# Two scans in a row on VectorE, and one GpSimd multiplication per group of states

## What was changed

VectorE issues both scans of a group directly after one another, and the drive of the next group follows them instead of standing between them. GpSimd waits for both scans of a group and multiplies all four states in one instruction, so its counter rises by one per group and not by two; the waits on it are renumbered. In ScalarE's order, the first decays of a group move from 0.65 to 0.70 of a group ahead of it, the second ones from 0.02 behind its start to 0.40 ahead of it.

```diff
@@ rows of C, in the DMA queue @@
-                        wait(hc_done, i * 32 + r * 16 + 4 * g - 4)
+                        wait(hc_done, i * UNITS + r * 8 + 2 * g - 2)
@@ weigh, on GpSimd @@
-                    for k in range(2):
-                        pool.wait_ge(scan_done, i * 32 + 2 * un + k + 3)
-                        if c == 0 and k == 0:
-                            pool.wait_ge(crow_loaded[g % 2], 16 * (i * 4 + 2 * r + g // 2 + 1))
-                        hs = h[:, un % NB, 2 * k:2 * k + 2, :]
-                        pool.tensor_tensor(hs, hs, crow[:, g % 2, 2 * k:2 * k + 2, :], ALU.mult).then_inc(hc_done, 1)
+                    pool.wait_ge(scan_done, i * 32 + 2 * un + 4)
+                    if c == 0:
+                        pool.wait_ge(crow_loaded[g % 2], 16 * (i * 4 + 2 * r + g // 2 + 1))
+                    hs = h[:, un % NB]
+                    pool.tensor_tensor(hs, hs, crow[:, g % 2], ALU.mult).then_inc(hc_done, 1)
@@ turn, on ScalarE @@
-                    steps_ += [(e // 2 - 0.65 if e % 2 == 0 else e // 2 + 0.02, "decays", e) for e in range(2, 34)]
+                    steps_ += [(e // 2 - 0.7 if e % 2 == 0 else e // 2 - 0.4, "decays", e) for e in range(2, 34)]
@@ total, on TensorE; halve, on VectorE @@
-                        pe.wait_ge(hc_done, i * 32 + 2 * un + 2)
+                        pe.wait_ge(hc_done, i * UNITS + un + 1)
-                    dve.wait_ge(hc_done, i * 32 + 2 * un + 2)
+                    dve.wait_ge(hc_done, i * UNITS + un + 1)
@@ turn, on VectorE @@
                         scan(i, s, 0)
+                        scan(i, s, 1)
                         if s + 1 < UNITS:
                             drive(i, s + 1)
                         elif has_next:
                             drive(i + 1, 0)
-                        scan(i, s, 1)
                         if s >= 1 and s - 1 in PRE:
                             halve(i, s - 1)
```

## What the kernel has to compute

```python
dA = jnp.exp(jnp.einsum('bdl,dn->lbdn', delta, A))
dBu = jnp.einsum('bdl,bnl,bdl->lbdn', delta, Bm, x)

def step(h, ab):
    h = ab[0] * h + ab[1]
    return (h, h)
_, hs = lax.scan(step, jnp.zeros_like(dA[0]), (dA, dBu))
y = jnp.einsum('lbdn,bnl->bdl', hs, Cm) + Dp[None, :, None] * x
```

## Baseline

| | |
|---|---|
| time, median of 3 | 2916.98 us (2909.63 to 2917.1) |
| profiled execution, its own time | 2915.28 us |
| its span | 2913.6 us |
| mean granted TensorE clock | 0.869 |
| TensorE matmul busy | 2236.1 us (77%) |
| VectorE busy | 2151.5 us (74%) |
| ScalarE busy | 1205.8 us (41%) |
| GpSimd busy | 1102.2 us (38%) |

### Its profile

The page is one execution under the profiler, slowest core; times in us unless marked ns, Lnnn a source line. Parts: engine busy times, 40 slices in busy tenths (PEclk is TensorE's granted clock), DMA queues, the critical chain, the costliest instruction groups (busy, mean ns, idle before and its releaser), DMA issues. The chain is left out here.

```text
span 2913.6 us, 27960 instructions
## 1 busy us (share of the span) xinstructions
PE 2236.1 (77%) x9417; PEld 1368.6 (47%) x9417; DVE 2151.5 (74%) x2098; ACT 1205.8 (41%) x2033; POOL 1102.2 (38%) x549
## 2 busy tenths in 40 slices
PE   3606789798797978979788786118899899998997
PEld 2304533233332333323333232016788778877886
DVE  6600088989899897998979989575685686766855
ACT  1003356455464545545455453244333433343332
POOL 0072068768577685775857757000000000000000
PEclk7857889899898999989989898558899899998998
DMA  6012233223232232322223231520000000000000
GB/s 246 0 29 88 92 111 125 110 87 121 81 116 107 90 121 68 129 96 100 107 81 116 92 112 49 133 89 12 1 19 4 14 18 0 18 18 0 14 12 4
DMA packets 110231, 206.21 MB, mean 71 GB/s; under 512 B 10488, under 2 KB 87475, under 8 KB 93152
## 3 DMA queue, kind: packets, MB, share of 16 engines
q1 hardware_dynamic: 104288, 195.90, 18.9%
q0 software_dynamic: 5888, 9.61, 1.7%
HBM read 181.72 MB, written 27.26 MB: 72 GB/s over the span
## 5 line engine op out<-in xcount | busy, mean ns | idle before, releaser
L394 POOL TENSOR_TENSOR m_h<-m_h,m_crow 128x1024 f32<-128x1024 f32 x256 | 765.5, 3003 | 408.0 <-DVE m_h L706 402.7
L706 DVE TENSOR_TENSOR_SCAN m_h<-m_dA,m_h 128x1024 f32<-128x1024 f32 x256 | 579.7, 2278 | 141.7 <-ACT m_dA L492 140.2
L638 PE MATMUL m_psY<-m_h,mc_ident 128*128 128x512 f32 x768 | 384.8, 640 | 106.1 <-DVE m_h L712 99.0
L492 ACT ACTIVATE m_dA<-m_delta,m_negA 128x510 f32<-128x510 f32 x512 | 328.5, 678 | 264.9 <-DVE m_h L706 263.9
L607 PE MATMUL m_psF<-m_G,mc_wf 128*128 128x512 f32 x640 | 319.3, 648 | 38.9 <-ACT m_Z L503 38.9
L699 DVE TENSOR_TENSOR m_h<-m_brow,m_dx 128x2048 f32<-128x2048 f32 x128 | 324.3, 2534 | 7.6 <-PE m_psY L638 7.5
L638 PEld LDWEIGHTS m_psY<-m_h,mc_ident 128*128 128x128 f32 x768 | 153.3, 204 | 321.5 <-issue 182.6
L1445 PE MATMUL a_bank<-a_XT,a_M 128*128 128x128 f32 x1536 | 208.6, 289 | 47.5 <-DVE a_XT L1770 46.8
L607 PEld LDWEIGHTS m_psF<-m_G,mc_wf 128*128 128x128 f32 x640 | 127.9, 206 | 218.2 <-issue 166.1
L1445 PEld LDWEIGHTS a_bank<-a_XT,a_M 128*128 128x128 f32 x1536 | 193.6, 202 | 67.5 <-DVE a_XT L1770 50.9
L1620 ACT ACTIVATE a_QT<-a_bank 128x256 f32<-128x256 f32 x192 | 74.4, 388 | 348.7 <-PE a_bank L1445 348.7
(11 more groups left out here) (314 smaller groups left out, 3351.7 us busy)
## 6 DMA issues: line engine op xcount, KB each, us to landing
m_brow<-bc_scratch SPq DMA_DIRECT2D x64, 1024.0 KB, 4.7
m_crow<-bc_scratch SPq DMA_DIRECT2D x64, 1024.0 KB, 4.5
cr_convw<-in_convw SPq DMA_DIRECT2D x1, 5120.0 KB, 22.7
e_w<-in_w SPq DMA_DIRECT2D x16, 256.0 KB, 2.8
slots_scratch<-r_zeros SPq DMA_DIRECT2D x1, 2560.0 KB, 9.5
e_xs<-slots_scratch SPq DMA_DIRECT2D x8, 320.0 KB, 4.8
rows_scratch<-e_ys POOLq DMA_DIRECT2D x8, 320.0 KB, 4.7
xrows<-in_x SPq DMA_DIRECT2D x4, 512.0 KB, 5.1
```

The costliest lines, as they stand in the source:

```text
L394: pool.tensor_tensor(hs, hs, crow[:, g % 2, 2 * k:2 * k + 2, :], ALU.mult).then_inc(hc_done, 1)
L492: ins = act.activation(dA[:, e % 2, n, :, 1:], dr, ACT.Exp, scale=negA[:, r, k:k + 1])
L638: mm = pe.matmul(psY[:, c, :], lhsT=ident[:], rhs=turned(h[:, un % NB, n, :]), start=False, stop=un >= 14 and n == last - 1)
L706: dve.tensor_tensor_scan(hq, dA[:, k].rearrange("p n s l -> p (n s l)"), hq, 0.0, ALU.mult, ALU.add).then_inc(scan_done, 1)
```

## On the chip

Run time went up by 2.3%.

The changed kernel took 2982.03 us at the median (2977.37 to 2988.62), against 2916.35 us (2909.63 to 2917.1) for the kernel before, measured beside it: a ratio of 1.0232, 95% interval 1.021 to 1.0253. It is slower by 2.3%. The profiled execution's span is 2978.6 us against 2913.6, 65.0 us more.

The account below looks back on a forecast made before the run. The prediction placed the effect in the state-space stage, where VectorE has the most work. From 2917 us it took 80 off for additions, added 80 for input products and took 56 off for decays: 2861 us, range 2780 to 2955.

Parts of the forecast that it names:

- contention of VectorE with GpSimd: State-space stage: VectorE and GpSimd wait for one another, about 137 us lost at 64 halving additions; predicted net change nothing.
- Halving additions, 80 us back: VectorE's halving additions behind odd groups' input products meet less GpSimd contention: 60% of 137 us, 80 us, taken back.
- Later multiplications running into the input product, 80 us charged: GpSimd's multiplication, about 4.64 us, barely fits under two scans, 4.56 us; late ones delay VectorE's next input product: 80 us lost.
- Earlier decays, 56 us back: ScalarE's second decays move ahead 0.42 of a group, needed about a quarter earlier: 40% of scans' 140 us wait, 56 us, saved.
- The way to the other side, 3021 us: GpSimd keeps hold through consecutive multiplications; every second VectorE input product waits 4.64 us, 297 us in all, giving about 3021 us.

## Afterwards

### Why the prediction was wrong

It forecast 2861 us, in a range of 2780 to 2955; the kernel took 2982.03 us, 2.3% slower than before. Its sum let the contention of VectorE with GpSimd come out at nothing: 80 us back at the halving additions (the additions of VectorE that halve TensorE's work for every second group), 80 us lost at the input products (the drives). It took another 56 us back for earlier decays.

The main cause: one GpSimd multiplication of 4.35 us now becomes ready just as VectorE goes through two instructions in a row that read two tensors each, the input product and, in every second group, the halving addition. GpSimd waits out the first and is served ahead of the second, which waits for the whole multiplication. This met 45 of the 64 halving additions. The halving additions rose from a median of 1.200 to 5.519 us and from 207.6 to 275.8 us in all, 68.2 us where VectorE's whole busy time rose by 69.1 and the span by 65.0. With the multiplication cut into two instructions and all else kept, the addition was let in after the first (3.362 us) and the kernel took 2915.33 us, 0.9998 of the time before. With the long multiplication kept, but begun only when the addition was done, additions took 1.281 us and the kernel 2892.39 us.

The terms of the sum, one by one:

- **Halving additions, 80 us back: the step that failed, with its sign wrong.** The reason given was that GpSimd's gathers lie between an even group's multiplication and the odd group's, so the addition behind the odd group's scans would find GpSimd busy with them. In the trace the last gather ends at 507.19 us and the odd group's scans at 508.62: GpSimd has been free for 1.4 us and asks for access 0.17 us after the input product has begun. GpSimd was free at that point in 27 of the 32 odd groups that gathers precede. Busy with other work of its own, it did leave 16 additions alone, at about 1.5 us each. The prediction never asked who is served when the product ends, with GpSimd waiting and the addition next in VectorE's order. In place of 80 us back, the additions lost 68.2 us more than before.
- **Later multiplications running into the input product, 80 us charged.** The mechanism was right but mis-sized: the input products lost 18.8 us more than before. Eight of the 128 met a late multiplication and took 7.9 to 8.3 us, where 2.266 is the median; for most others the multiplication of about 4.4 us fitted under the two scans of 2.28 us.
- **Earlier decays, 56 us back.** Scans waited 129.3 us for decays instead of 140.2, so the term measured 10.9 us. VectorE also needs the second decays sooner: with the old order of decays put back into the changed kernel the wait was 256.3 us and the kernel took 3073.43 us. The new place pays for the new order of scans and leaves little over.
- **The way to the other side, 3021 us.** It named the right object, GpSimd's hold, but had it go through consecutive multiplications and fall on every second input product, 64 times. That happened to the eight products just named, which lost about 47 us in all; what cost more is one multiplication ahead of the addition.

The rival explanations fell. The new orders of VectorE and ScalarE alone, with GpSimd multiplying two states at a time as before, took 2911.54 us (0.9992 of before, interval 0.9979 to 1.0005). The single multiplication alone, in the old orders, took 3000.79 us, with the input product held at a median of 4.405 us instead of 2.266. That the states are multiplied later, so that TensorE waits and the additions only fill that time, is no cause either: begun later still, behind the addition, the same multiplications made the kernel faster, 2892.39 us. With the addition moved ahead of the input product the kernel took 2963.99 us: the addition fell to 1.265 us and the products rose from 343.1 to 506.9 us.

The Trainium skill, SBUF — State Buffer, section "Who interferes with whom", states that a VectorE instruction with two SBUF inputs contends with a GpSimd instruction that reads SBUF, and that issue order decides which of them blocks. The trace agrees for single instructions: the multiplication issued at 508.70 us waits for the product of 508.53, and the addition issued at 510.72, with 1.09 us of its own, lasts 5.52 us and ends 1.09 us after the multiplication. It does not agree for a pair of the kernel before: an addition issued at 547.74 us waited for both halves, though the second one started at 550.0. The same section states that a VectorE instruction with at most one SBUF input does not contend outside the two-port modes. The trace agrees here too: the scan, with its decays in PSUM, took 2.256 to 2.292 us in all 256 cases.

Not all is settled. With the long multiplication begun after the addition, VectorE's busy time fell by 145 us and the time by only 90; in that run the scans waited 53 us more for decays, which covers most of the difference, but no run separates it.

### What to carry to other kernels

Where two engines exclude one another for whole instructions, one long instruction in place of two short ones takes away the gap in which the other could get in: here the same work cost 67 us more in one piece (2982.03 against 2915.33 us). Before two such instructions of one engine are put behind one another, ask what the other engine has ready when the first of them ends; a signal that released the other engine after the second one took the wait away here (1.281 us per addition), though part of it went to other instructions. An instruction that needs no shared access, put between the two, was not tried. A duration far above the shortest one for the same shape is the sign of it, since the profile counts this wait as busy.

### What the runs showed of the hardware that was not expected

- GpSimd, kept waiting by an instruction of VectorE, is served at its end, ahead of VectorE's next one, even when that one follows without a gap: in the changed kernel, with the addition right behind the input product, 45 of the 64 additions took about 5.5 us. With two half multiplications the two engines then took turns (product, half, addition, half: 7.58 us for GpSimd's pair).
- VectorE, kept waiting by an instruction of GpSimd, was not always served at its end. In the kernel before, a pair of GpSimd's that began without waiting ran through in 4.64 us with an addition waiting, with the new orders alone another ran through in 4.65 us with an input product waiting, and in the changed kernel two whole multiplications ran through in 8.99 us with an input product waiting. What decides between these cases and the turns above was not tried.
- One tensor read can be enough for the wait: with the long multiplication begun behind the addition, a scaling by a constant (tensor_scalar) of 128 x 4 values took about 3.46 us in seven of eight cases, ending right after a multiplication of GpSimd's, and 0.17 us in the eighth, beside which none ran. No run shows in which mode it worked.
- Size does not matter for the wait: a product of 128 x 4 values took 4.358 us at the mean before and 0.162 us after the change, because in the changed kernel no multiplication ran beside it.
